# The weights' loads issued after the third piece of the input has landed

**Trace summary.** The page is one execution under the profiler, slowest core; times in us unless marked ns, Lnnn a source line. Parts: engine busy times, 40 slices in busy tenths (PEclk is TensorE's granted clock), DMA queues, the critical chain, the costliest instruction groups (busy, mean ns, idle before and its releaser), DMA issues. The chain is left out here.

```text
span 204.5 us, 4914 instructions; the slowest of 8 cores (203.0 to 204.5 us)
## 1 busy us (share of the span) xinstructions
PE 184.4 (90%) x1832; PEld 108.4 (53%) x1832; DVE 142.2 (70%) x338; ACT 134.6 (66%) x274; POOL 131.0 (64%) x137
## 2 busy tenths in 40 slices
PE   0059989999999999999999999999999899999991
PEld 0056443554667565646565656655556446566640
DVE  3369969648376756686667488677767678979353
ACT  2049294466586787877777878787888786766210
POOL 8900060007549678689777999989999985895100
PEclk9999999999999999999999999999999999999999
DMA  5891014200124150000014403000000000000034
GB/s 147 247 320 56 0 40 117 79 0 3 40 61 102 32 118 1 3 3 0 5 39 80 116 22 97 0 3 3 3 0 3 0 3 0 3 2 3 0 139 171
DMA packets 6303, 10.55 MB, mean 52 GB/s; under 512 B 1160, under 2 KB 2312, under 8 KB 6280
## 3 DMA queue, kind: packets, MB, share of 16 engines
q1 hardware_dynamic: 6280, 10.24, 18.1%
HBM read 3.93 MB, written 1.57 MB: 27 GB/s over the span
## 5 line engine op out<-in xcount | busy, mean ns | idle before, releaser
L975 POOL TENSOR_TENSOR p_lo<-p_f 128x512 f16<-128x512 f32 x86 | 99.7, 1181 | 28.1 <-ACT p_f L613 27.7
L613 ACT ACTIVATE p_f<-score_ps 128x512 f32<-128x512 f32 x128 | 76.6, 605 | 30.0 <-PE score_ps L485 28.4
L771 DVE CUSTOM_DVE_ANT_0 pair_max<-sm_ps,excess 128x512 bf16<-128x512 f32 x64 | 44.1, 688 | 40.0 <-ACT excess L635 31.5
L498 PE MATMUL o_ps<-v_sb,p_f 128*128 128x97 f16 x512 | 52.4, 205 | 0.0
L500 PE MATMUL o_ps<-v_sb,p_lo 128*128 128x49 f16 x512 | 49.5, 184 | 0.0
L484 PE MATMUL score_ps<-qx,kx 97*128 97x512 f16 x128 | 48.3, 377 | 1.2 <-DMA qx<-max_t 0.6
L485 PE MATMUL score_ps<-qx,kx 96*128 96x512 f16 x128 | 48.5, 379 | 0.0
L498 PEld LDWEIGHTS o_ps<-v_sb,p_f 128*128 128x128 bf16 x512 | 41.7, 97 | 12.0 <-DVE p_lo L785 0.2
L500 PEld LDWEIGHTS o_ps<-v_sb,p_lo 128*128 128x128 f16 x512 | 38.9, 96 | 11.3
L635 ACT ACTIVATE excess<-sm_ps 128x512 f32<-128x512 f32 x64 | 38.3, 598 | 6.2 <-PE sm_ps L467 6.2
L785 DVE TENSOR_TENSOR p_lo<-p_f 128x512 f16<-128x512 f32 x42 | 39.5, 951 | 1.2 <-ACT p_f L613 1.2
(11 more groups left out here) (138 smaller groups left out, 240.2 us busy)
## 6 DMA issues: line engine op xcount, KB each, us to landing
kx<-qk SPq DMA_DIRECT2D x12, 192.0 KB, 3.4
p_f<-w_qkv_t SPq DMA_DIRECT2D x3, 576.0 KB, 9.9
x_res<-x SPq DMA_DIRECT2D x6, 256.0 KB, 6.7
out<-x_res SPq DMA_DIRECT2D x6, 256.0 KB, 2.4
qx<-qk SPq DMA_DIRECT2D x12, 96.0 KB, 2.3
wp_st<-w_proj_t SPq DMA_DIRECT2D x1, 576.0 KB, 11.2
kx<-qk SPq DMA_DIRECT2D x4, 128.0 KB, 2.4
qx<-qk SPq DMA_DIRECT2D x4, 64.0 KB, 2.0
```

Of the source, the lines that this page charges most:

```text
L498: nc.tensor.matmul(bank[:, q * VW:q * VW + 2 * D + 1], p_hi[:, r, c], v_sb[:, mt, u, 0:2 * D + 1], start=(mt == 0 and q == 0), stop=False, ...
L613: nc.scalar.activation(p_f[:, g % PRING, :], score_ps[g % RING][:], ACT.Exp, scale=SCALE).then_inc(p_ready, 1)
L771: nc.vector.tensor_tensor_reduce(pair_max[:, k % 2, :], sm_ps[1][:], excess[:, k % 2, :], 1.0, LEAST, ALU.add, ALU.max, max_row[:, n % 2, ...
L975: nc.gpsimd.tensor_tensor(p_lo[:, r, :], p_f[:, r, :], p_hi[:, r, :], ALU.subtract).then_inc(plo_pool, 1)
```

**Starting point.**

| what | value |
|---|---|
| time, median of 3 runs | 206.09 us (206.0 to 206.69) |
| the profiled execution's own time | 206.0 us |
| its span, slowest core (core 7) | 204.5 us |
| spans of the 8 cores | 203.0 to 204.5 us |
| PE busy | 184.4 us, 90% of the span |
| DVE, ACT, POOL busy | 142.2, 134.6, 131.0 us |
| first square of weights (Q) on ACT starts | 12.10 us |
| second (K) | 14.25 us |
| first normalised piece on DVE starts | 15.59 us |
| first product of Q on PE starts | 17.88 us |

**Task.**

```
x: (8, 384, 32, 32) f32;  w_qkv (1152, 384), w_proj (384, 384), b_proj (384)
g = v.reshape(B_, 32, C_ // 32, H_, W_)
h = ((g - mean(g)) / sqrt(var(g) + 1e-5)).reshape(v.shape)
tokens = h.reshape(B, C, N).transpose(0, 2, 1)
qkv = tokens @ w_qkv.T                       # 8 heads of 48
attn = softmax(q @ k^T * 48 ** -0.5)
out = (attn @ v).transpose(...).reshape(B, N, C) @ w_proj.T + b_proj
return x + out
```

**Patch.** Between the issue of the last input piece and the issue of Q's weights SP now waits until the third input piece (`x_loaded[2]`, the first half of the second channel tile) has landed. The order of the transfers, their sizes and their queue stay as they are. The loads of the projection's weights and of the bias, which SP issues afterwards, move behind the same wait.

```diff
             for piece in range(CT * NH):
                 t, c = piece // NH, tokens(piece % NH)
                 sp.dma_start(x_res[:, t, c], x[:, t, c]).then_inc(x_loaded[piece], 16)
+
+            sp.wait_ge(x_loaded[CT - 1], 16)
             for i in (Q, K, V):
                 sp.dma_start(mats[i][0], w_qkv_t[:, :, i * C:(i + 1) * C]).then_inc(w_loaded[i], 16)
             sp.dma_start(wp_st[:], w_proj_t).then_inc(w_loaded[PROJ], 16)
```

**Forecast.** The prediction took the start-up as bounded by loads, with K's weights landing 1 to 3 us earlier and part of that lost: 206.1 - 1.5 = 204.6 us, between 203.2 and 206.9.

**Outcome.** The kernel now needs 1.0% more time.

The changed kernel took 208.16 us (median of 6 runs, 207.98 to 209.12) against 206.19 us (206.0 to 206.69) for the kernel before in the same comparison: ratio 1.0105, 95% interval 1.0087 to 1.0123. That is 2 us slower where 1.5 us faster was forecast, and outside the forecast range.

The account below looks back on a forecast made before the run.

Parts of the forecast that it names:

- K's landing bounds the start and reaches the end: Start-up, TensorE's first product: waits through fillers and squares for K's weights; what K's landing gains or loses reaches the end one for one.
- the weights' issue causes the dip of the rate from 3.6 us on: Input loads: weights' issue disturbs input in flight; without it third piece lands near 5 us, sixth near 7.5, about 3 earlier.
- One figure in the working: Loads between 3.6 and 7.5 us: about 0.66 MB not moved, a loss of 1.9 us, putting K near 13.2 us.
- the issue would move to about 5.1 us, and that this would be harmless: SP's issue of Q's weights: moves from 3.60 to about 5.1 us, and the queues do not run dry.
- The conditional part: Load queues: with Q's issue at about 5.1 us they still hold input, so they do not run dry.
- the forecast gain: Whole kernel: K lands 1 to 3 us earlier, part of it lost; 1.5 us off 206.1.
- The strongest way to the other side: Input loads: dip not the weights' doing, third piece near 8.2 us, K about 0.8 us later, 206.9 us; slower overall 0.22.

**Why the prediction was wrong.**

**The main cause of the measured outcome.** The wait moves the request for Q's and K's weights from 3.60 us to 6.8 to 8.1 us, after most of the input has been moved; the queues run low or empty, and K's weights land later: K's squares start at 15.39 instead of 13.95 us in the mean of the cores, and at 17.02 instead of 14.51 us on the latest. The first product follows them by 3.63 us on the slowest core in both kernels, and what follows it takes as long as before: from the first product to the end it was 186.6 us before (204.5 - 17.88) and 187.0 us after (207.6 - 20.65). With Q's and K's loads put back ahead of the same wait, and V's, the projection's and the bias's left behind it, the kernel took 206.02 us against 206.12: all of the loss is in those two loads. With a wait that is tied to GpSimd's fills and not to the input, and lets the weights go at 7.48 us on every core, the kernel took 208.05 to 209.43 us: a delay alone is enough for a loss of this size, whatever the wait is for.

**That K's landing bounds the start and reaches the end: right.** Over the seven kernels timed the time rises, but for a step within the measurement's spread, with the start of K's squares, from 206.0 us at 13.94 to 210.66 us at 18.07 in the mean of the cores.

**That the weights' issue causes the dip of the rate from 3.6 us on: wrong, and the step that failed.** The prediction read the cause off a coincidence, the rate falling in the slice in which the issue begins. In the changed kernel nothing is issued from 3.55 to 8.08 us on core 1, and the rate falls there all the same, to 55 GB/s. The third piece was first used at 7.38 us in the mean of the cores before (7.10, 8.35, 7.15, 7.32, 6.55, 7.30, 6.96, 8.34) and at 7.39 us after, not near 5 us. For the third piece there was no contention to remove. The last pieces did gain from the weights' absence: the step behind all statistics starts at 10.26 us in the mean, against 10.96 before; but nothing waits for it, since the products wait for K's squares. The trace of before had shown the first two pieces landing well and the rest late; it could not tell the weights' issue from anything else that begins at that time. One figure in the working was off as well, without weight for the outcome: from 3.6 to 7.5 us 0.66 MB were moved, and what was missing against 350 GB/s is 0.71 MB, or 2.0 us instead of 1.9.

**That the issue would move to about 5.1 us, and that this would be harmless: half right.** It moved to 7.38 us, because it follows the third piece. The conditional part held: with the wait on the second piece the issue was at 5.00 us, the rate stayed at 187 GB/s or more from 7.5 to 15 us, and the kernel took 206.15 against 206.12 us. It did not bring the forecast gain either: the third piece, used at 7.52 us in the mean, came no earlier than before.

**The strongest way to the other side had the mechanism but not the size.** It was that the third piece still lands near 8.2 us, the queues run nearly dry and K lands 0.8 us later, for 206.9 us. The time was 208.16. The term that was too small is K's delay, for whose 0.8 us the prediction gave no working. In the profiled execution, which at 209.12 us is 1 us longer than the median, it was 1.45 us in the mean of the cores and 2.51 us between the latest cores of the two traces; the median time lost 1.97 us. Two things were left out. One is that the metric takes the unluckiest of 8 cores. The other is that the rate comes back slowly and unequally: on core 1 it is 0 at 9.6 us and Q's squares start 6.77 us after the issue; on core 3, whose rate never reached zero, they start 7.14 us after it, and on core 4 4.42 us. The chance of 0.22 given to slower was too low, since the whole forecast hung on one reading of one coincidence.

**What to carry to other kernels.**

Before a load is delayed to make room for another, look for a stretch in which it is absent and see whether the other really runs faster; two things that begin in the same slice are not yet cause and effect. A wait in front of loads on the critical path is free only while the queues hold enough earlier work: here about 1.4 us of delay cost nothing that could be measured (the interval is 0.2% wide to each side), 2.1 us cost 1 us, 3.8 us cost 2 us, and 6 us cost 4.5 us. Loads that nobody needs soon can be held back at no cost, but here that brought nothing either.

**What the runs showed of the hardware.**

**A slow stretch follows the start of the stream, and comes again after a restart.** In the kernel whose weights wait for the last input piece, bytes begin to move near 1.8 us and again near 10.8 us on core 0. Both times the rate rises above 350 GB/s and then drops, to 89 GB/s in the slice from 4.8 us and to 133 GB/s in that from 15.0 us. In slices of 0.5 us the lowest rate after the restart is in those from 14.5 to 15.5 us on seven cores (46 to 129 GB/s) and at 15.0 us on core 3 (172), though the issues were 9.23 to 10.24 us, so up to 1 us apart. What makes the dip was not settled; the weights' issue does not make the first one, since it is there with none in flight.

**Asking to moving takes about a microsecond at the start and 1.4 us or more at the restart.** On that core the issue began at 9.65 us and the slice from 10.2 to 10.8 us is still 0, so at least 1.15 us passed; in slices of 0.1 us the first bytes stand at 11.1 us, 1.45 us after the issue began, and at 10.7 us on core 2, which asked at 9.25. At the start of the kernel before the input is asked for at 0.80 us, and the first bytes stand at 1.7 us on core 1 and 1.9 us on core 0. The Trainium skill, "DMA: Bandwidth & Descriptors", section "Latency and other measured facts", gives about 600 ns to the first byte for a transfer issued by SP; the measurements here are longer, and they decide.

**When the weights are asked for late, two neighbouring cores no longer move their loads equally fast.** In the profiled execution of the changed kernel cores 1, 3, 5 and 7 had spans of 206.3 to 207.6 us and cores 0, 2, 4 and 6 of 203.6 to 204.5 us; before, neighbours were within 0.8 us. In another execution of the changed kernel the spans were 206.5, 203.7, 204.8, 206.2, 206.1, 204.0, 206.4, 205.4, so it is now one, now the other core of a pair. The DMA view of core 6 after, 0 to 20 us in slices of 0.5 us, asked at 6.78 us and never empty:

```profile
DMA  0002879999379789978999999989999850000000
GB/s 0 0 0 66 250 209 311 291 303 180 70 201 213 188 287 340 265 95 264 347 286 359 332 304 313 277 230 326 335 353 353 351 168 1 0 0 0 0 0 0
```

And of its neighbour, core 7, asked at 7.44 us and empty at 9.0 us:

```profile
DMA  0001779996297999710467978989989899996100
GB/s 0 0 0 16 160 266 311 320 221 86 53 135 213 328 340 352 291 53 0 34 86 224 206 194 258 230 240 280 206 227 316 316 378 427 424 378 232 65 0 0
```

From 10.5 to 15.0 us core 6 moves 230 to 359 GB/s and core 7 mostly 190 to 280; when core 6 has ended, core 7 reaches 427. Together they move 544 GB/s in the mean of these slices, against 653 in the same slices before, so the pair also moves less, and not only divides it otherwise. Being asked later is not needed for it: with the wait to 7.48 us on every core Q's squares start at 12.14 us on core 6 and 14.29 on core 7, and at 12.04 on core 5 and 13.74 on core 4. The Trainium skill, "HBM Reference", section "Specifications (TRN2)", says that two cores share one memory domain, with about 358 GB/s for each when both stream and more for one alone. The 427 GB/s of a core left alone agree with it; that the two shares are so unequal after a late issue is what this trace adds, and why they are was not tried.
